# First attention: eight of the sixteen score blocks added by GpSimd, bias products issued first

**Profiler page.** One profiled execution on the slowest core, in us unless ns is written; L12 is line 12 of the kernel. 1 busy time (PEld: TensorE's weight loads), 2 busy tenths in 40 slices (PEclk: granted clock), 3 DMA queues, 4 the chain that ended last, 5 costly groups with the idle time before them and its releaser, 6 DMA issues.

```text
span 641.4 us, 11486 instructions
## 1 busy us (share of the span) xinstructions
PE 571.5 (89%) x4062; PEld 458.3 (71%) x4062; DVE 448.2 (70%) x977; ACT 260.9 (41%) x762; POOL 319.4 (50%) x387
## 2 busy tenths in 40 slices
PE   2899999976989899997889999999999899988783
PEld 1777777766887566554788898898888577766672
DVE  6999999999784622222776776776664478888946
ACT  3534444332424233331053443443443468676420
POOL 0246886677441277683576766766765122121201
PEclk9899999997979999999899999999999999999867
DMA  6300000351005135313000003300000000001001
GB/s 249 92 20 18 17 17 18 100 229 70 18 26 182 29 107 190 106 34 96 19 18 18 1 16 102 130 2 2 1 2 0 10 9 19 11 10 18 2 2 65
DMA packets 15926, 33.28 MB, mean 52 GB/s; under 512 B 3181, under 2 KB 12301, under 8 KB 14973
## 3 DMA queue, kind: packets, MB, share of 16 engines
q1 hardware_dynamic: 13517, 26.38, 12.6%
q0 software_dynamic: 2208, 6.03, 3.0%
q10 hardware_dynamic: 144, 0.14, 0.1%
HBM read 27.39 MB, written 5.14 MB: 51 GB/s over the span
## 4 chain that ended last, share of the span: by engine, by line
PE 49%; issue 20%; DVE 12%; POOL 7%; POOLq 6%; ACT 3%; DVEq 2%; DMA 1%
PE PS L2133 8%; PE PS L2091 6%; PE PS L1808 4%; PE PS L2001 4%; PE PS L2107 3%; PE PS L1793 3%; PE PS L1851 2%; ACT WK L1651 2%; POOL X L574 2%; PE PS L2022 2%; PE PS L2117 1%; PE PS L1777 1%; POOL back_dram L668 1%; PE PS L1750 1%; PE PS L2020 1%
## 5 line engine op out<-in xcount | busy, mean ns | idle before, releaser
L1436 ACT ACTIVATE WK<-PS 128x256 f32<-128x256 f32 (+4 forms) x158 | 64.9, 450 | 75.4 <-PE PS L2117 14.4
L2091 PEld LDWEIGHTS PS<-XT,big 128*128 128x128 f32 x512 | 61.3, 196 | 9.9 <-DVE WK L1264 6.2
L2091 PE MATMUL PS<-XT,big 128*128 128x128 f32 x512 | 65.5, 283 | 2.9 <-DVE WK L1237 2.4
L1651 ACT ACTIVATE WK<-PS,nmx 128x64 f32<-128x64 f32 (+1 forms) x128 | 41.5, 357 | 64.7 <-DVE nmx L1272 64.7
L2133 PE MATMUL PS<-big,WK 128*128 128x256 f32 x256 | 56.7, 380 | 0.7 <-ACT WK L1436 0.7
L570 POOL TENSOR_TENSOR ve<-mv,const 128x1 f32<-128x1 f32 x16 | 3.0, 189 | 102.1 <-DVE mv L769 102.1
L2133 PEld LDWEIGHTS PS<-big,WK 128*128 128x128 f32 x256 | 48.0, 190 | 7.7 <-ACT WK L1436 1.5
L715 POOL TENSOR_TENSOR WK<-WK 128x512 f32<-128x512 f32 x32 | 41.1, 1286 | 19.1 <-DVE WK L1264 19.1
L1264 DVE TENSOR_TENSOR WK<-PS,const 64x512 f32<-64x512 f32 x64 | 44.1, 688 | 0.9
L1808 PE MATMUL PS<-WK,const 128*128 128x256 f32 x192 | 42.4, 379 | 0.0
L309 POOL TENSOR_TENSOR WK<-down 128x320 f32<-128x320 f32 x32 | 22.0, 719 | 41.0 <-DVE WK L862 40.9
(11 more groups left out here) (333 smaller groups left out, 1415.2 us busy)
## 6 DMA issues: line engine op xcount, KB each, us to landing
gu_w<-in_gu_w SPq DMA_DIRECT2D x1, 3528.0 KB, 11.3
WK<-taps_dram SPq DMA_DIRECT2D x16, 128.0 KB, 3.0
WK<-in_expert_down_w SPq DMA_DIRECT2D x1, 2048.0 KB, 7.5
big<-in_wq SPq DMA_DIRECT2D x1, 2048.0 KB, 7.7
big<-in_wo SPq DMA_DIRECT2D x1, 2048.0 KB, 8.5
signs<-back_dram SPq DMA_DIRECT2D x8, 256.0 KB, 2.8
down<-in_ctxE SPq DMA_DIRECT2D x1, 1536.0 KB, 11.2
x_dram<-X SPq DMA_DIRECT2D x8, 128.0 KB, 1.7
```

Source lines behind the costliest of these rows:

```text
L1436: return act.activation(dst, src, ACT.Copy)
L1651: last = act.activation(weights(i)[:, n * w:(n + 1) * w], PS[:, k, n * w:(n + 1) * w], ACT.Exp, bias=nmx[:, b % 2, h:h + 1], scale=D1 ** - ...
L2091: last = pe.matmul(item_ps(2 + i)[:, n * T:(n + 1) * T], wq[:, k, c:c + D1], XT[:, b % 2, k, :], start=(k == 0), stop=(k == KC - 1))
```

**Old kernel.**

| | us |
|---|---|
| median of 3 runs | 645.34 (642.64 to 645.95) |
| profiled execution: its own time | 643.19 |
| profiled execution: its span | 641.4 |
| busy in the span: TensorE matmul / VectorE / Pool / ScalarE | 571.5 / 448.2 / 319.4 / 260.9 |
| busy from 65 to 85 us, inside the stage: TensorE / VectorE / Pool / ScalarE, of 20.00 | 19.87 / 18.55 / 17.32 / 7.63 |
| mean granted clock of TensorE | 0.96 of full; 1.00 from 65 to 125 us |

**Computes.**

```python
def _bitlinear(x, w, b):            # x rounded to 127 steps of its row maximum, w to its sign
    ...
    return jnp.einsum('...i,oi->...o', x_q, w_q) * (x_scale * w_scale / 127.0) + b
def step(kv_state, inp):
    qi, ki, vi, gi = inp
    attn = jax.nn.softmax(jnp.einsum('blhd,blgd->blhg', qi, ki) * scale, axis=-1)
    local = jnp.einsum('blhg,blgd->blhd', attn, vi)
    ...
...
x = _layernorm(x + _L0_attn_ref(x, ...), axis=-1)
```

**Change tried.** The Pool adds blocks 8 to 15 onto blocks 0 to 7 in place as soon as VectorE's first product is there, ahead of its convolution products, and TensorE sums eight blocks. The bias products of batches 2 to 7 are issued before the weights' products, two of 512 columns instead of one behind each of the three column ranges. One semaphore is merged into another (w_signed and A_k_bias become w_formed), which frees one for A_half.

```diff
@@ -201,7 +201,7 @@
         back_in = [sem(f"back_in{p}") for p in range(2)]
         bf_made = sem("bf_made")
         pads_clear = sem("pads_clear")
-        w_made, w_abs_sum, w_signed = (sem(n) for n in ("w_made", "w_abs_sum", "w_signed"))
+        w_made, w_abs_sum, w_formed = (sem(n) for n in ("w_made", "w_abs_sum", "w_formed"))
         x_in = [sem(f"x_in{n}") for n in range(2)]
         stats = sem("stats")
         ln_scale = sem("ln_scale")
@@ -210,7 +210,7 @@
         toep_in = [sem(f"toep_in{p}") for p in range(2)]
         conv_kv, conv_half, conv_mm, conv_out = (sem(n) for n in ("conv_kv", "conv_half", "conv_mm", "conv_out"))
         names = {
-            "A": "k_bias x_by xq xqT xqT_sb x_bias qkv deq qk s sub exp pv att div ss z by xq2 xq2T xq2T_sb y",
+            "A": "half x_by xq xqT xqT_sb x_bias qkv deq qk s sub exp pv att div ss z by xq2 xq2T xq2T_sb y",
             "B": "xT qx g o",
             "C": "xT xT_sb lg ch rank hot inv src eidx d ex gu silu act aT aT_sb y acc"
                  " tx tx_sb tgu tsilu tact taT taT_sb ty ty_sb stats rstd normed",
@@ -597,6 +597,11 @@
                 pool.tensor_tensor(shift[:, q, :], nmean[:, q, :], rstd[:, q, :], ALU.mult).then_inc(ln_scale, 1)
 
 
+            def add_score_terms(b):
+
+                pool.wait_ge(S["A_qk"], 2 * b + 1)
+                pool.tensor_tensor(qk_terms[:, 0:1024], qk_terms[:, 0:1024], qk_terms[:, 1024:2048], ALU.add).then_inc(S["A_half"], 1)
+
             def add_proj_bias(bs):
                 n = bs.stop - bs.start
                 pool.tensor_tensor(X[:, bs, :], X[:, bs, :], proj_b.unsqueeze(1).broadcast_to([P, n, C]), ALU.add)\
@@ -620,6 +625,7 @@
 
             for t in range(-1, B + 3):
                 if 0 <= t + 1 < B:
+                    add_score_terms(t + 1)
                     pool.wait_ge(S["A_qk"], 2 * (t + 1) + 2)
                     conv_heads((2 * t + 2, 2 * t + 3))
                 if 0 <= t < B:
@@ -842,7 +848,7 @@
                                          qkv_b[:, 0:2 * C], ALU.mult, ALU.add)
                 dve.wait_ge(S["A_qkv"], 2 * b + 2)
                 if b == 0:
-                    dve.wait_ge(S["A_k_bias"], 1)
+                    dve.wait_ge(w_formed, 3)
                 dve.scalar_tensor_tensor(qkv_of(b)[:, 2 * C:4 * C], qkv_ps[:, 2 * C:4 * C], x_step[:, b:b + 1],
                                          vk_b, ALU.mult, ALU.add).then_inc(S["A_deq"], 1)
                 dve.drain()
@@ -1505,21 +1511,21 @@
                     .then_inc(S["A_xq2T_sb"], 1)
 
             act.wait_ge(qkv_in, 16)
-            act.activation(qkv_sign, qkv_w, ACT.Sign).then_inc(w_signed, 1)
+            act.activation(qkv_sign, qkv_w, ACT.Sign).then_inc(w_formed, 1)
             copy_xqT(0)
             for k in range(KC):
                 last = act.activation(k_sign[:, k, :].rearrange("p (g d) -> p g d", g=H0),
                                       qkv_w[:, k, P:P + C].rearrange("p (d g) -> p g d", g=H0), ACT.Sign)
-            last.then_inc(w_signed, 1)
+            last.then_inc(w_formed, 1)
             act.wait_ge(qkv_b_in, 16)
             copy(vk_b[:, C:2 * C].rearrange("p (g d) -> p g d", g=H0),
                  qkv_b[:, P:P + C].rearrange("p (d g) -> p g d", g=H0))
-            copy(vk_b[:, 0:C], qkv_b[:, 2 * C:3 * C]).then_inc(S["A_k_bias"], 1)
+            copy(vk_b[:, 0:C], qkv_b[:, 2 * C:3 * C]).then_inc(w_formed, 1)
             copy_xqT(1)
             act.wait_ge(S["A_x_by"], 2)
             quantise_x(2)
             act.wait_ge(w0_in, 64)
-            act.activation(proj_sign, proj_w, ACT.Sign).then_inc(w_signed, 1)
+            act.activation(proj_sign, proj_w, ACT.Sign).then_inc(w_formed, 1)
             copy(causal_bf[:, :], cst("causal"))
             copy(before_bf[:, :], cst("before")).then_inc(bf_made, 1)
 
@@ -1770,17 +1776,18 @@
                 pe.wait_ge(S["A_xqT_sb"], b + 1)
                 if b:
                     pe.wait_ge(S["A_deq"], dequantised(b - 1))
+                if b == SUMMED:
+                    pe.wait_ge(w7_in, 80)
+                if b >= SUMMED:
+                    for lo in (0, 2 * C):
+                        pe.matmul(qkv_ps[:, lo:lo + 2 * C], scale_rows[:, b, :], bias_rows[:, lo:lo + 2 * C],
+                                  start=True, stop=False, skip_group_check=True)
                 for lo, w in ((0, qkv_sign[:, :, 0:512]), (512, qkv_sign[:, :, 512:768]), (768, k_sign)):
                     if b == 0 and lo == 768:
-                        pe.wait_ge(w_signed, 2)
+                        pe.wait_ge(w_formed, 2)
                     for k in range(KC):
                         last = pe.matmul(qkv_ps[:, lo:lo + w.shape[2]], xqT[:, b, k, :], w[:, k, :],
-                                         start=(k == 0), stop=(k == KC - 1 and b < SUMMED))
-                    if b == SUMMED:
-                        pe.wait_ge(w7_in, 80)
-                    if b >= SUMMED:
-                        last = pe.matmul(qkv_ps[:, lo:lo + w.shape[2]], scale_rows[:, b, :], bias_rows[:, lo:lo + w.shape[2]],
-                                         start=False, stop=True)
+                                         start=(k == 0 and b < SUMMED), stop=(k == KC - 1), skip_group_check=b >= SUMMED)
                     if lo != 512:
                         last.then_inc(S["A_qkv"], 1)
 
@@ -1788,10 +1795,10 @@
 
                 if b:
                     pe.wait_ge(S["A_sub"], b)
-                pe.wait_ge(S["A_qk"], 2 * b + 1)
-                for d in range(D0):
+                pe.wait_ge(S["A_half"], b + 1)
+                for d in range(D0 // 2):
                     last = pe.matmul(scores_ps[:, 0:C // 2], ident, qk_terms[:, d * P:(d + 1) * P],
-                                     start=(d == 0), stop=(d == D0 - 1))
+                                     start=(d == 0), stop=(d == D0 // 2 - 1))
                 last.then_inc(S["A_s"], 1)
 
             def value_sums(b):
@@ -1857,7 +1864,7 @@
             pe.wait_ge(w_made, 1)
             pe.matmul(PS[:, 4, 0:1], ones, wsc[:, 0:1], start=True, stop=True).then_inc(w_abs_sum, 1)
             transpose_xq(1)
-            pe.wait_ge(w_signed, 1)
+            pe.wait_ge(w_formed, 1)
             qkv(0)
             for t in range(-1, B + 1):
                 if 0 <= t - 1 < B:
@@ -1873,7 +1880,7 @@
                 if t == -1:
                     pe.wait_ge(w_made, 3)
                     pe.matmul(PS[:, 4, 1:2], ones, wsc[:, 1:2], start=True, stop=True).then_inc(w_abs_sum, 1)
-                    pe.wait_ge(w_signed, 3)
+                    pe.wait_ge(w_formed, 4)
                     pe.wait_ge(bf_made, 2)
                 if 0 <= t - 2 < B:
                     project(t - 2)
```

**After the run.** Change in run time: +1.4%.

| | before | after |
|---|---|---|
| median, us | 645.64 (642.64 to 647.32, 4 runs) | 653.97 (652.05 to 654.47, 4 runs) |
| profiled execution: its own time | 643.19 | 653.74 |
| its span | 641.4 | 651.9 |
| busy in the span: TensorE / VectorE / Pool | 571.5 / 448.2 / 319.4 | 556.4 / 450.7 / 359.0 |

The ratio is 1.0141, 95% interval 1.0114 to 1.0167: slower, with 8.3 us between the medians. TensorE is busy for 15 us less, the Pool for 40 us more.

The account below looks back on a forecast made before the run. It took TensorE as the chain in the first attention's steady part, with VectorE limiting the gain and the Pool paying. Sum: 645.3 - 3.9 + 7 = 648.4 us; predicted 648.0 us, range 640.5 to 655.5.

Parts of the forecast that it names:

- The Pool is held while VectorE multiplies two operands from SBUF, and the add lands in its only open stretch: First attention's steady batches: VectorE's score and value products hold the Pool about 9 us of each 16.57; the add follows.
- The add itself takes 2.2 us of the Pool: New Pool add of 1024 columns, estimated at 2.2 us from the convolution products' rate of 2.75 us for 1280 columns.
- The Pool slips 1.5 to 2 us a batch for about four batches, 7 us in all, and that is the whole price: After the early batches' slack is used, Pool work pushed toward VectorE's value products makes the Pool late, costing 7 us.
- The middle can win 3.9 us, as VectorE can't follow further: Middle six batches: VectorE's only visible wait for TensorE is 0.65 us a batch, so at most about 3.9 us gained.
- That gain comes from the halved score sum, and the bias order is worth little: TensorE in a batch: eight blocks fewer give back 1.8 us; bias products in two instructions instead of three, worth little.
- From the sixth batch the Pool is in the chain, so its lateness lands on the end: First attention's late batches: the chain already runs through the Pool, so its slip delays the end of the stage.

**Why the prediction was right in direction and short in size.**

It forecast 648.0 us, range 640.5 to 655.5, slower the likeliest; 653.97 was measured. The range held it near its upper end, but its sum had a loss of 3.1 us where 8.3 came.

**The main cause.** The Pool's added work, 2.35 us a batch, costs 11 to 12 us: without the add, but with everything else of the change, the kernel took 641.64 us, against 653.97 with it. (That is 12.3; each against the kernel before of its own runs, 645.64 and 644.35, it is 8.3 + 2.7 = 11.0.) A second kernel had all sixteen blocks on TensorE and an add of the same size whose result nobody reads; it took 655.06 us against 644.35. So it isn't that TensorE waits for the Pool's sums; it is the Pool's work as such. The mechanism is seen in the trace: the four convolution products lasted 7.03 us instead of 2.75 with VectorE's value products inside them, and VectorE's own two-operand instructions lasted 1.77 us longer in a late batch. When the Pool wrote zeros instead of adding, it ran beside a two-operand product of VectorE at full speed (two memsets in 2.02 us), and that kernel took 648.68 us against 644.34.

Where the time lies, from VectorE's timelines in us. "Middle" is from the second to the last batch's first score product, "last part" from there to the first gating product of the next stage:

| kernel | middle | last part | median |
|---|---|---|---|
| before | 93.27 | 34.28 | 645.64; 644.35 beside the runs below |
| the change without the Pool's add | 90.89 | 33.55 | 641.64 |
| the change | 97.37 | 38.10 | 653.97 |
| the change, half of the later convolution products left out | 93.51 | 34.06 | 646.10 |
| before, with zeros written by the Pool | 93.10 | 37.65 | 648.68 |

**Step by step.**

- *The Pool is held while VectorE multiplies two operands from SBUF, and the add lands in its only open stretch.* Right, by the runs just told. In the late batches the Pool's earlier work reaches into the stretch too: the add begins at 97.20, where VectorE's reduction begins at 94.59, and the convolution products meet the value products at 100.25. The Trainium skill, "SBUF — State Buffer", section "Who interferes with whom", says that a VectorE instruction with two SBUF inputs contends with a GpSimd instruction that reads SBUF and not with one that only writes, and that issue order decides who blocks. The trace agrees: the Pool's reading products lost 4.28 us beside a pair of VectorE's products of 5.03 us, VectorE's multiply took 1.14 us instead of 0.43 behind a Pool add that had begun first, and memsets ran beside a product at 0.95 to 1.0 us each.
- *The add itself takes 2.2 us of the Pool.* 2.35 us measured in the steady batches; in the first three batches it was held too and took 4.2 to 4.3.
- *The Pool slips 1.5 to 2 us a batch for about four batches, 7 us in all, and that is the whole price.* This is the step that was too small: the whole price was 11 to 12 us. The middle alone came out near the 7, at 97.37 - 90.89 = 6.5 us, partly by luck: only the last two batches slipped by the forecast amount (17.47 - 15.78 = 1.7 us each), the four before them by 0.5 to 1.3. The forecast named the holding of the Pool alone. The exclusion works both ways: in a late batch VectorE's own instructions lasted 1.77 us longer, about the batch's whole slip (0.71 on one multiply, 0.55 on the value products, 0.51 on a subtraction). What the sum had no term for is the last part: 38.10 - 33.55 = 4.6 us. There the Pool's last convolution products came 2.91 us late for TensorE, and VectorE waited 3.22 us for the value sums behind them. The start gave the other 0.7 us.
- *The middle can win 3.9 us, as VectorE can't follow further.* As a bound it held: 2.7 us of gain was measured without the add, the batch going from 16.57 to 15.8 us.
- *That gain comes from the halved score sum, and the bias order is worth little.* Wrong as to the bias order, which gives all of it; whether the halved sum alone would give the same was not tried. With the bias order alone the kernel took 641.62 us against 644.35 (ratio 0.9955, 0.9938 to 0.9972); with the halved sum added to it and no Pool add, 641.64. The bias products in front cut TensorE's stretch from the transposes to the projection from 85.06 - 83.03 = 2.03 us to 1.62 and took away VectorE's 0.65 us wait. The halved sum then found nobody waiting: TensorE waited 2.18 us for ScalarE instead. The columns are the same; what differs is the weight loads. Those of the kernel before, and behind them those of the kernel with the bias order alone, one batch each:

```profile
83.67 0.09 PEld L1782 LDWEIGHTS PS<-gu_w,XT 48*128 48x128 bf16 x1 [0.42 <-issue]
83.98 0.11 PEld L1777 LDWEIGHTS PS<-signs,gu_w 128*128 128x128 bf16 x2 [0.23 <-issue]
84.31 0.09 PEld L1782 LDWEIGHTS PS<-gu_w,XT 48*128 48x128 bf16 x1 [0.21 <-issue]
84.52 0.11 PEld L1777 LDWEIGHTS PS<-gu_w 128*128 128x128 bf16 x2
84.84 0.09 PEld L1782 LDWEIGHTS PS<-gu_w,XT 48*128 48x128 bf16 x1 [0.21 <-issue]
```
```profile
81.32 0.11 PEld L1777 LDWEIGHTS PS<-gu_w,XT 48*128 48x128 bf16 x2
81.85 0.55 PEld L1783 LDWEIGHTS PS<-signs,gu_w 128*128 128x128 bf16 x4 [0.42 <-issue]
82.41 0.21 PEld L1783 LDWEIGHTS PS<-gu_w 128*128 128x128 bf16 x2
```

Alternating between 128-row and 48-row weights shows four idle gaps, 0.42 + 0.23 + 0.21 + 0.21 us; with the bias products in front there is one, 0.42 us. Counting columns, as the prediction did, misses this. That the gaps are what the 0.41 us consists of is read from the traces, and no run shows it by itself.

- *From the sixth batch the Pool is in the chain, so its lateness lands on the end.* Right in outcome: the first gating product came 8.6 us later. The reading behind it was not. The chain's row that names the Pool (at 108.27, in the seventh batch) is the start of convolution products for which the Pool had stood idle, waiting for VectorE's second score product:

```profile
108.27 2.75 POOL L309 TENSOR_TENSOR WK<-down 128x320 f32<-128x320 f32 x4 [4.65 <-DVE WK L862]
```

  So the Pool did not set the pace there. In the changed kernel it has no idle time within a batch but the gaps at its drains.

Load on the Pool, dose by dose: with the add and half of the later convolution products 646.1 us; with the add and all of them 654.0; without the add and with all of them 641.6. So 1.4 us of the Pool's work a turn is worth 7.9 us over the stage, about half of it in the middle (97.37 to 93.51) and half in the last part (38.10 to 34.06). A one-column instruction of the Pool that met two score products lasted 4.2 us.

**What to carry to other kernels.**

An engine's idle share is not its free time. Before work goes to the Pool, find in the timeline the stretches in which VectorE has no instruction with two operands from SBUF, and add up what the Pool already does there; a one-column instruction that takes 4 us is a sign that they are full. And before halving work on the engine of the chain, count how far the next engine can follow: here 0.65 us a batch, and putting the small bias products first was enough to take it. Price the last part of a stage by itself too: here it took 4.6 us of the 11 to 12, as TensorE waited for the late products and VectorE for TensorE.

**What the runs showed of the hardware.**

- Exclusion costs both sides: the Pool's four products lasted 4.28 us longer with two value products of VectorE inside them, and VectorE's multiply of 256 columns took 1.14 us instead of 0.43 behind a Pool instruction that had begun first.
- A Pool instruction that only writes isn't held: a memset of 1024 columns took about 1.0 us both beside a two-operand product of VectorE and beside a reduction.
- Three bias products of 48 rows between products of 128 rows came with four gaps between weight loads, 0.21 to 0.42 us each; two bias products in front of them left one, and TensorE's stretch was 0.41 us shorter.
